# Two-layer graph attention on one core: fewer, larger query and key loads, and inverse sums and division moved ahead of two copies on VectorE

## The diff under test

A head's queries and keys are loaded by four transfers on 64 partitions instead of eight on 32. The query transfers read one part twice, by a broadcast dimension of the source. VectorE inverts in tile 2 of a chunk instead of tile 3, and inverting and dividing come ahead of the two copies of that tile instead of behind them. The last inversion of a stage falls in the loop.

```diff
-INVERT_AT = 3
+INVERT_AT = 2
 DIVIDE_AT = 2
...
-        QK_IN = 16 * 8
+        QK_IN = 16 * 4
...
             def load_qk(r, j):
                 heads = slice(j * HD, (j + 1) * HD)
-                for row, part in enumerate((0, 0, 1, 1)):
-                    sp.dma_start(q_st[row * HD:(row + 1) * HD, j].bitcast(F32), scratch.q[r, part, heads, :]).then_inc(qk_loaded[j], 16)
-                for row, part in enumerate((0, 1, 0, 1)):
-                    sp.dma_start(k_st[row * HD:(row + 1) * HD, j].bitcast(F32), scratch.k[r, part, heads, :]).then_inc(qk_loaded[j], 16)
+
+                for i in range(2):
+                    sp.dma_start(q_st[i * 2 * HD:(i + 1) * 2 * HD, j].bitcast(F32),
+                                 scratch.q[r, i, heads, :].unsqueeze(0).broadcast_to([2, HD, N])).then_inc(qk_loaded[j], 16)
+                for i in range(2):
+                    sp.dma_start(k_st[i * 2 * HD:(i + 1) * 2 * HD, j].bitcast(F32), scratch.k[r, :, heads, :]).then_inc(qk_loaded[j], 16)
...
             for x in range(LAST + TRAIL):
                 if x < LAST:
                     negate(x)
-                if x >= TRAIL:
-                    copy_half(x - TRAIL, 0)
-                    copy_half(x - TRAIL, 1)
+
                 cc = x // CT
                 if x % CT == INVERT_AT and cc:
                     invert(cc - 1)
                 if x % CT == DIVIDE_AT and 2 <= cc < LAST_CHUNK:
                     divide(cc - 2)
+                if x >= TRAIL:
+                    copy_half(x - TRAIL, 0)
+                    copy_half(x - TRAIL, 1)
...
             divide(LAST_CHUNK - 2)
-            invert(LAST_CHUNK - 1)
             divide(LAST_CHUNK - 1)
```

## What the kernel has to compute

```python
# layer 0: edges weigh in, missing edges are masked
h = relu(layernorm(x))
q, k, v = split_heads(h @ Wq + bq), split_heads(h @ Wk + bk), split_heads(h @ Wv + bv)
scores = einsum('bhqd,bhkd->bhqk', q, k) / sqrt(32)
scores = where(adj > 0, scores + beta * adj, -9e15)
x = x + merge_heads(softmax(scores) @ v)
# layer 1: adj is added to the scores, rows that are zero everywhere give zero
h = relu(layernorm(x))
a = einsum('bnhd,bmhd->bhnm', h @ Wq.T, h @ Wk.T) * 384 ** -0.5 + adj
a = nan_to_num(softmax(where(all(a == 0), -inf, a)))
x = x + (a @ (h @ Wv.T + bv)) @ Wo.T + bo
```

## The kernel as it stood

| | before |
|---|---|
| median of three runs | 3894.56 us |
| profiled execution, its span | 3901.47 us, 3899.9 us |
| TensorE busy | 3689.2 us, 95% |
| VectorE busy | 3175.2 us, 81% |
| ScalarE busy | 2963.7 us, 76% |
| window 500 to 1900 us (most of the first `attend`) | TensorE 1360.63, ScalarE 1284.77, VectorE 1239.26 of 1400 us; granted clock 0.99 |
| window 2300 to 3750 us (the second `attend`) | TensorE 1433.18, ScalarE 1356.69, VectorE 1304.01 of 1450 us; granted clock 1.00 |
| query and key loads (L489, L491) | 768 of 128 KB each; median 2.7 and 3.1 us from issue to landing |
| inverting (L640, L642), dividing (L649), one chunk | 0.19 and 0.21 us; 0.41 us |

### One profiled run, no edit

One profiled execution on the slowest core, in us unless ns is written; L12 is line 12 of the kernel. 1 busy time (PEld: TensorE's weight loads), 2 busy tenths in 40 slices (PEclk: granted clock), 3 DMA queues, 4 the chain that ended last, 5 costly groups with the idle time before them and its releaser, 6 DMA issues. The chain is left out here.

```text
span 3899.9 us, 89071 instructions
## 1 busy us (share of the span) xinstructions
PE 3689.2 (95%) x31752; PEld 2896.6 (74%) x31752; DVE 3175.2 (81%) x5938; ACT 2963.7 (76%) x5392; POOL 713.7 (18%) x291
## 2 busy tenths in 40 slices
PE   7997799999999999999699979999999999999968
PEld 6886577777777777777588867777777777777758
DVE  5665699999989989989566669989989999999955
ACT  3323699999999999999222259999999999999941
POOL 0000671634434251610000000000000000000025
PEclk9998899999999999999799989999999999999989
DMA  5566334434535244442577755344344444352438
GB/s 193 225 238 218 121 107 138 111 117 110 147 85 155 82 145 107 124 111 68 193 284 277 279 172 145 104 127 117 121 141 112 121 110 137 95 154 75 109 118 291
DMA packets 261912, 573.74 MB, mean 147 GB/s; under 512 B 58961, under 2 KB 140785, under 8 KB 261521
## 3 DMA queue, kind: packets, MB, share of 16 engines
q1 hardware_dynamic: 248354, 513.52, 42.3%
q0 software_dynamic: 13168, 55.05, 4.3%
HBM read 391.40 MB, written 176.96 MB: 146 GB/s over the span
## 5 line engine op out<-in xcount | busy, mean ns | idle before, releaser
L635 DVE CUSTOM_DVE_ANT_0 rows_attend<-s_ps_attend,bias_attend 128x1024 f32<-128x1024 f32 x1536 | 1834.1, 1212 | 76.8 <-POOL bias_attend L571 26.3
L595 ACT ACTIVATE rows_attend<-rows_attend,neg_max_attend 128x1024 f32<-128x1024 f32 x1536 | 1781.2, 1160 | 34.2 <-DVE neg_max_attend L635 34.2
L720 PEld LDWEIGHTS t_ps_attend<-ident_attend,rows_attend 128*128 128x128 f32 x12288 | 1409.5, 141 | 334.8 <-issue 98.1
L720 PE MATMUL t_ps_attend<-ident_attend,rows_attend 128*128 128x128 f32 x12288 | 1620.8, 275 | 17.6 <-DVE probs_attend L479 16.4
L479 ACT COPY probs_attend<-t_ps_attend 128x512 f32<-128x512 f32 x1920 | 1117.6, 582 | 189.2 <-PE t_ps_attend L720 174.0
L707 PE MATMUL s_ps_attend<-k_st_attend,q_st_attend 128*128 128x512 f32 x3072 | 1098.9, 439 | 76.3 <-DMA k_st_attend<-k_parts 65.5
L479 DVE COPY probs_attend<-t_ps_attend 128x512 f32<-128x512 f32 x1152 | 792.0, 688 | 243.2 <-PE t_ps_attend L720 243.2
L734 PE MATMUL o_ps_attend<-probs_attend,v_attend 128*32 128x256 f32 x12288 | 743.7, 383 | 1.8 <-DVE out_t_attend L649 1.8
L734 PEld LDWEIGHTS o_ps_attend<-probs_attend,v_attend 128*32 128x32 f32 x12288 | 361.4, 110 | 337.4 <-issue 140.5
L707 PEld LDWEIGHTS s_ps_attend<-k_st_attend,q_st_attend 128*128 128x128 f32 x3072 | 466.4, 192 | 117.6 <-DMA k_st_attend<-k_parts 80.7
L362 PE MATMUL unit_ps_project<-h_t_project,w_parts_project 128*128 128x512 f32 x1728 | 423.8, 400 | 0.0
(11 more groups left out here) (46 smaller groups left out, 1364.7 us busy)
## 6 DMA issues: line engine op xcount, KB each, us to landing
q_st_attend<-q_parts SPq DMA_DIRECT2D x768, 128.0 KB, 2.7
k_st_attend<-k_parts SPq DMA_DIRECT2D x768, 128.0 KB, 3.1
bias_attend<-in_adj SPq DMA_DIRECT2D x128, 512.0 KB, 7.4
q_parts<-parts_project SPq DMA_DIRECT2D x48, 1024.0 KB, 3.9
k_parts<-parts_project SPq DMA_DIRECT2D x48, 1024.0 KB, 3.9
x_project<-in_x POOLq DMA_DIRECT2D x18, 1536.0 KB, 7.5
v_rows<-v_out_project SPq DMA_DIRECT2D x32, 768.0 KB, 4.3
v_attend<-v_rows SPq DMA_DIRECT2D x48, 512.0 KB, 3.4
```

The lines of the kernel that those rows point to most:

```text
L595: nc.scalar.activation(rows[:, n % 4], rows[:, n % 4], ACT.Exp, bias=neg_max[:, n // TILES % 2, t:t + 1], scale=-1.0, accum_out=row_sums[: ...
L635: nc.vector.tensor_tensor_reduce(out=rows[:, n % 4], in0=s_ps[:, n % 2], in1=bias[:, b % 2, q], scale=-1.0, scalar=BIG, op0=ALU.add, op1=A ...
L720: last = nc.tensor.transpose(t_ps[:, (2 * n + half) % T_BANKS, k * P:(k + 1) * P], rows[:, n % 4, half * HALF + k * P:half * HALF + (k + 1 ...
```

## Measured

Change in run time: +77.9%.

| | before | after |
|---|---|---|
| median | 3896.71 us (4 runs) | 6930.34 us (4 runs, 6928.99 to 6932.37) |
| ratio | | 1.7786, 95% interval 1.7755 to 1.7817 |
| TensorE busy | 3689.2 us, 95% | 4065.0 us, 59% |
| mean granted clock | 0.980 | 0.783 |
| query and key loads | 768 + 768 of 128 KB | 384 + 384 of 256 KB |

The kernel became 78% slower. First the page of the changed kernel: the clock, the DMA share and the rate in 40 slices, the cause of TensorE's idle time, and the loads.

The account below looks back on a forecast made before the run. The prediction took TensorE to be full in both attend stages, waiting for almost nothing but query and key loads. Gains of 20 + 8 + 27 = 55 us took 3894.6 to 3840 us, range 3815 to 3874 with 8 chances in 10.

Parts of the forecast that it names:

- The failing step: Query and key loads in both attend stages: four issues a head instead of eight shorten TensorE's waits, 20 plus 8 us gained.
- 20 us of gain in the steady parts: Steady parts of both attend stages: the fourth head leaves SyncE about 5 us sooner, removing 20 of 22.9 us of waits.
- 8 us at their starts: Near the starts of both attend stages: bytes stay but issues shrink, so 8 of 42.6 us of load waits go.
- late landing: The wider query and key transfers might land late, making the gain less than 55 us; no size given.
- The strongest way to the other side: Division waits for value products, holding back the low copy: TensorE waits 0.3 us in 192 chunks, 58 us, giving 3925 us; slower 0.04.
- The step on VectorE's order: Inverting and dividing, 0.81 us, move into VectorE's 0.67 us idle gap behind the value products, removing TensorE's waits: 27 us.
- The count of 148 waits at 0.18 us: TensorE's wait of 0.18 us for VectorE before following passes, met 148 times, goes away: 27 us.
- SyncE's queue: Steady load waits in both attend stages come from a head's eight issues taking 3.6 us there; 20 of 22.9 us go.
- The two parts together: Load gains of 20 and 8 us plus 27 us from VectorE's order in the attend stages: 55 us.

## Review

### Why the prediction was wrong

**The main cause.** The query and key loads of the change have a source of 2 x 32 rows, and such a transfer ran on about two of the sixteen DMA engines. A head's 1 MB came every 20.3 us at a DMA share of 0.14, with exactly two packets in flight for 93% of a stretch of 23 us, while TensorE wants a new head every two tiles, about 3.7 us. With a source of 64 neighbouring rows instead (other rows than the right ones, all else as in the change) the kernel took 3833.65 us instead of 6930.34, at a share of 0.89 while loads ran. With one transfer for a head's queries and one for its keys, each repeating 32 rows four times, so that the leading dimension is 4, the same bytes came in 10.3 us a head, the share was 0.27 with four packets in flight, and the kernel took 5029.6 us. With the keys alone loaded in the 2 x 32 shape, without any broadcast, it took 5498.43 us. So neither the repeated reading nor the larger transfer is the cause, but the small number in the slowest dimension. Which of the sixteen engines they were the records do not tell. The Trainium skill, "DMA: Bandwidth & Descriptors", section "Why a DMA increments its semaphore by 16 and not by 1", says that a transfer is spread over the largest number of engines up to 16 that divides the slowest dimension, other than 1, of both access patterns; by that rule the change gets 2 engines and the shape with 4 gets 4, and the shares of 0.14 and 0.27 agree (2/16 = 0.125, 4/16 = 0.25).

**The failing step.** The prediction took the price of a wider load from the issue of a 512 KB load of the bias, 0.49 us, concluded that the fourth head of a group would leave SyncE about 5 us sooner, and counted 20 us of gain in the steady parts of the two stages and 8 us at their starts. It priced the issue and never the transfer: that 512 KB load has 128 rows as its slowest dimension, and the new ones have 2. It named late landing only as something that would make the gain less. The missing term was 63.3 us for each of 46 reloads, as a group took 123.1 us instead of 59.8: some 2910 of the 3031 us.

**The strongest way to the other side.** The prediction named one way to a slower kernel: the division holds back a copy by 0.3 us in each of 192 chunks, for 3925 us. With the eight loads put back and VectorE's new order kept, the kernel took 3856.86 us, faster than before, so that risk did not come true. The changed kernel does show 744.9 us of TensorE's waits for VectorE's copies, but in a group of the first stage read row by row VectorE itself waited 18.23 us in the division for divisors that were issued behind the slow loads, and the next heads still came 20.3 us apart. That wait comes about once a group (50 waits for 48 groups). What the new order costs or saves under slow loads wasn't measured by itself; in that group four heads at the pace of the loads and twenty tiles at nearly the old rate make up the 123.1 us, which leaves it room for little more than 1 us.

**The step on VectorE's order held in kind, and was sized low.** The forecast was 27 us. The run with the new order alone was 40 us faster than before: both halves of a chunk took 7.35 to 7.37 us where one had taken 7.57, and 192 x 0.2 us = 38 us is the larger count that the period gives. The count of 148 waits at 0.18 us saw less of it. In the same run the steady waits for loads fell from 22.9 us to 8.9 without fewer loads. So 14 us of what the prediction had put down to SyncE's queue, and counted for the loads, went with the new order.

**The gain from fewer transfers exists where all engines work.** The kernel with 64 neighbouring rows as source was 23 us faster than the one with eight loads in VectorE's new order (3833.65 against 3856.86 us). Its waits for loads were 1.0 and 0.9 us in the steady parts and about 34 us at the starts, where 42.6 us had been: the forecast 8 us there. An issue took 0.55 to 0.62 us, where 0.49 had been assumed. The two parts together, forecast at 55 us, were worth 63 us in that kernel, which however computes something else.

**The clock.** In the stretch in which TensorE mostly waited, 1400 to 1463 us, the mean granted clock was 0.61, between the levels 0.5 (1.2 GHz) and 1 (2.4 GHz), where before it was 1.00 in such stretches. It goes with the waits: right behind one of 11 to 16 us a pair of score operations took 1.22 us, and 0.71 us where TensorE had run on; by 1485 to 1500 us, with TensorE busy throughout, the clock was 1.00 again. The same operations at the lower clock are most of the 376 us by which TensorE's busy time grew.

### What to carry to other kernels

Before merging loads into fewer, larger ones, look at the slowest dimension of each side of the transfer: a repeat or a choice of parts placed in front makes it 2 or 4, and the number of DMA engines shrinks with it. Price a changed transfer from one of the same shape, not only of the same size, and price its landing beside its issue. In a profile, a long wait for a load together with a DMA share near 2/16 or 4/16 and a low rate says that a transfer isn't spread; a small transfer that follows in the same queue is then late too, and shows up as a wait for another engine.

### What the runs showed of the hardware

- The rate went with the leading dimension at equal bytes: 1 MB in 20.3 us with 2 (51.7 GB/s, 25.8 GB/s for each of two engines) and in 10.3 us with 4 (101.8 GB/s, 25.5 for each of four).
- A slow transfer is felt in issues too: the median key issue took 4.05 us in the changed kernel and 0.42 before (the median query issue, which comes first, 0.55 and 0.42). The store of 128 KB of results landed after 4.7 us at the median instead of 2.0. With the eight loads put back and VectorE's new order kept it was 2.7, so a part of this rise comes with the new order.
- An engine's own pace depended on how many ran: a 4 KB packet took 159 ns at the median with two or four packets in flight, 240 ns in the kernel before (997 to 1022 us, 11 in flight in the mean) and 278 ns with the 64-row source (1041 to 1062 us, 14 in the mean). So two of sixteen engines moved 51.7 GB/s, while two sixteenths of the 211 GB/s measured at a share of 0.89 are 26.
- With 64 rows in the slowest dimension the loads of 256 KB landed in 4.4 and 5.3 us at the median, those of 128 KB in 2.7 and 3.1 us: the gain of 23 us came without earlier landing of the single transfer.
